# Projection of the fused loop two steps sooner; expert weights in two raw buffers, the first pair loaded stages ahead, the order of the experts written out

## The chip, the cores and the metric

One Trainium2 chip, one core of it. The metric is the device time of one execution in microseconds (us). The time shown is the median of three runs. Everything is float32.

## The reference

A small vision tower on 32 images of 3x128x128. Cut to what matters here:

```python
t = performer(unfold(x, 7, 4, 2), a1)          # 1024 patches of 147 per image
t = performer(unfold(image(t), 3, 2, 1), a2)   # 256 patches of 576 per image
h = unfold(image(t), 3, 2, 1) @ proj_w + proj_b  # 64 patches of 576 -> 192
h = concatenate([cls_tok, h])                  # 65 tokens x 32 images = 2080
h = h + attention(layernorm(h))
h = h + attention_with_affine_norm(h)
# first mixture: 8 experts, hidden 768, the best two of each token
logits = layernorm(h) @ gate_w.T + gate_b
h = h + sum_over_best_two(score * (gelu(t @ w1[e].T + b1[e]) @ w2[e].T + b2[e]))
h = h + state_space(layernorm(h))
# second mixture: 8 experts, hidden 469, the best one of each token
h = h + silu(x @ W1[e].T) * (x @ W2[e].T) @ W3[e].T
```

## The kernel before

The kernel is written by hand for each engine. Every stage is a block in which each engine runs its own list of instructions, and a new block begins when all engines have ended the last. Semaphores order the engines inside a block. All loads and stores of the parts spoken of here are issued by SP, in the order in which its code stands, so whatever stands behind a wait of SP waits too.

**The fused loop** (`tokens`, a block of its own) takes the 32 images two at a time: 16 items, `steps` = 16. The loop is a software pipeline: in iteration `t` every engine does a different phase for item `t`, `t-1`, `t-2` and so on. The steps of an item that matter here are these. SP `load(i)` fetches the patches, 12 DMAs (line 99). DVE normalises them (L1050), PE turns them and multiplies (L1250, L1259). After the attention and the small network DVE `finish(i)` adds the last piece (L1106) and SP `store(i)` writes the tokens to device memory, 4 DMAs (L950). The last unfold is done by reading them back: SP `reload(i)`, 6 DMAs (L961) into `PX[i % 2]`. PE `proj_turn(i)` transposes that (L1336), ACT (L1194) and DVE (L1112) copy it out, PE `proj_matmuls(i)` multiplies by the projection (L1347), DVE `proj_out(i)` copies the result (L1117), and SP `put(i)` writes it to `h0` (L966). Before, PE does `proj_turn` for item `t-7` and `proj_matmuls` for `t-8` in iteration `t`, so after the last item's own work five items are still to be projected.

**The expert stages** (`experts`, called once as `moe` with hidden 768 and two slots, once as `glu` with hidden 469 and one slot) have two blocks that matter: `route` and `tiles`. In `route` PE does four things. It transposes the weights of all 8 experts (`body(e)`: lines 2383 and 2388, 10 groups of transposes for `moe`, 12 for `glu`, copied out by ACT). It transposes the normalised rows and multiplies them by the gate (`norm.turn` with `logits`, L1827 and L2404). It does two matmuls that rank the tokens (L2415, L2416), when DVE has found the best experts. It does 20 matmuls for each slot that invert the assignment (L2423), when DVE has made `inlane` and `intile`. The raw weights arrive in two pairs of buffers (`raw1`, `raw2`), expert `e` in pair `e % 2`. SP loads expert `e` when all transposes of expert `e-2` are done. In `tiles` GpSimd gathers rows by the result, and PE begins with L2655.

Before, PE's order in `route` is: experts 0 and 1, gate, expert 2, rank, expert 3, experts 4 to 7 in a loop of pairs with run-time indices, then the matmuls of the slots. The two first loads are issued in the `route` block itself.

The stages around: `attention` ("at", then "fa"), `experts` ("moe"), `state_space` ("ssm"), `experts` ("glu"). In the first block of `attention` SP waits for its weights and then tells PE (`s_b`); in that of `state_space` it does so with `s_c`.

Of the kernel before, what the change touches and what calls it, by code (L numbers as in the profile page):

```python
# [875 lines left out]
def tokens(nc, later, dst, h0, cls):  # L876
# [10 lines left out]
    with ExitStack() as ctx:  # L887
# [52 lines left out]
        def _(sp):  # L940
# [88 lines left out]
        def _(dve):  # L1029
# [89 lines left out]
            for t in range(steps + 9):  # L1119
# [10 lines left out]
                if live(t - 9):  # L1130
                    proj_out(t - 9)
# [8 lines left out]
                if live(t - 8):  # L1140
                    proj_tail(t - 8)

        @block.scalar
        def _(act):
# [51 lines left out]
            for t in range(steps + 6):  # L1196
# [20 lines left out]
                if live(t - 6):  # L1217
                    proj_keep(t - 6)

        @block.tensor  # L1220
        def _(pe):
            def turn(i, k):
# [8 lines left out]
                elif k == 2:  # L1231
                    wait(pe, s["gelu"], upto(i - 2))
                    if not 0 < i - 2 <= steps:
                        wait(pe, s["pth"], upto(i - 6))
                        wait(pe, s["th2"], upto(i))
# [71 lines left out]
            def mlp1(i):  # L1307
                wait(pe, s["pth"], upto(i - 3))
                if not 0 < i - 3 <= steps:
                    wait(pe, s["th2"], upto(i + 3))  # L1310
                    wait(pe, s["gelu"], upto(i))
# [3 lines left out]
            def mlp2(i):  # L1315
                wait(pe, s["pt5"], upto(i - 3))
                if not 0 < i - 3 <= steps:
                    wait(pe, s["po"], upto(i - 4))
                    wait(pe, s["fin"], upto(i))
# [5 lines left out]
            def proj_turn(i):  # L1325
                wait(pe, s["th2"], upto(i + 7))
                if not 0 < i + 7 <= steps:
                    wait(pe, s["gelu"], upto(i + 4))
                    wait(pe, s["pth"], upto(i))
                wait(pe, s["po"], upto(i))  # L1330
                if not 0 < i <= steps:
                    wait(pe, s["fin"], upto(i + 4))
                    wait(pe, s["pt5"], upto(i))
# [5 lines left out]
            def proj_matmuls(i):  # L1339
                wait(pe, s["fin"], upto(i + 5))  # L1340
                if not 0 < i + 5 <= steps:
# [8 lines left out]
            for t in range(steps + 8):  # L1350
                if live(t - 8):
                    proj_matmuls(t - 8)
# [5 lines left out]
                if live(t - 7):  # L1358
                    proj_turn(t - 7)
# [44 lines left out]
def attention(nc, name, src, raw, rows, known, stats, w, second):  # L1404
# [4 lines left out]
    with ExitStack() as ctx:  # L1409
# [12 lines left out]
        with ExitStack() as ctx2:  # L1422
# [15 lines left out]
            def _(sp):  # L1438
# [9 lines left out]
                if second:  # L1448
# [5 lines left out]
                    n += 4  # L1454
                sp.wait_ge(s_w, 16 * n)
# [392 lines left out]
def state_space(nc, name, rows, known, stats, gains, bandc, w):  # L1848
# [18 lines left out]
    with ExitStack() as ctx:  # L1867
# [9 lines left out]
        with ExitStack() as ctx2:  # L1877
# [27 lines left out]
            def _(sp):  # L1905
# [19 lines left out]
                n += 5  # L1925
                sp.wait_ge(s_w, 16 * n)
# [287 lines left out]
def experts(nc, name, rows, base, h_out, known, stats, xs, ys, w, gated):  # L2214
# [14 lines left out]
    with ExitStack() as ctx:  # L2229
# [12 lines left out]
        with ExitStack() as ctx2:  # L2242
# [44 lines left out]
            raw1 = [s2.sbuf(f"raw1{p}", [PARTS, parts1, nft, DIM]) for p in range(2)]  # L2287
            raw2 = [s2.sbuf(f"raw2{p}", [HALF, 2, hidden]) for p in range(2)]
            s_in = [s2.sem(f"in{p}") for p in range(2)]
# [13 lines left out]
            ndma = (parts1 * (2 if left else 1)) + 1  # L2303

            def first_experts(body):
                body(0, 0)
                body(1, 1)

            def other_experts(eng, body, between=None):

                body(2, 0)
                if between:
                    between()
                body(3, 1)
                with eng.Fori(4, EXPERTS - 1, 2) as e:
                    body(e, 0)
                    body(e + 1, 1)
# [4 lines left out]
            def _(sp):  # L2322
# [4 lines left out]
                def body(e, p):  # L2327
                    wait(sp, s_t, njobs * (e - 1))
                    sp.sem_inc(s_gate, 1)
                    for part in range(parts1):  # L2330
                        frm = w["w1"][part]
                        sp.dma_start(raw1[p][:, part, 0:whole, :], dram(frm, e * (hidden * DIM), [(DIM, PARTS), (PARTS * DIM, whole), (1, DIM)])).then_inc(s_in[p], 16)
                        if left:
                            sp.dma_start(raw1[p][0:left, part, whole, :], dram(frm, e * (hidden * DIM) + whole * PARTS * DIM, [(DIM, left), (1, DIM)])).then_inc(s_in[p], 16)
                    sp.dma_start(raw2[p][:], dram(w["w2"], e * (hidden * DIM), [(hidden, HALF), (HALF * hidden, 2), (1, hidden)])).then_inc(s_in[p], 16)

                first_experts(body)
# [5 lines left out]
                sp.dma_start(dram(xs, 0, [(XW, 1), (1, XW)]), zeros[:]).then_inc(s_keep, 16)  # L2343
                sp.wait_ge(norm.normed, NTILE)
# [3 lines left out]
                other_experts(sp, body)  # L2348
# [25 lines left out]
            def _(pe):  # L2374
                def body(e, p):
                    pe.wait_ge(s_in[p], 16 * ndma * (e - p + 2) // 2 if isinstance(e, int) else (e - p) * (8 * ndma) + 16 * ndma)
                    for n, (kind, a, kb, ts) in enumerate(jobs):
# [3 lines left out]
                        if kind == 1:  # L2381
                            for f, (c0, k) in enumerate(ts):
                                last = nc.tensor.transpose(ps[0:HALF, b + PARTS * f:b + PARTS * f + k],
                                                           raw1[p][0:k, a, c0 // PARTS, HALF * kb:HALF * kb + HALF], ident[0:k, 0:k])
# [512 lines left out]
```

## Time and profile before

| what | before |
|---|---|
| median of 3 runs | 2009.88 us (2008.68 to 2012.89) |
| the profiled execution | 2009.32 us, of which the span from first to last instruction is 2006.9 us |
| PE busy | 1636.0 us (82%) |
| DVE, ACT, GpSimd busy | 1071.4, 772.4, 736.1 us |
| mean granted clock of PE | 0.894 of full |
| bytes moved by DMA | 158.12 MB, mean 79 GB/s |

PE is the engine with the most work, so the first question for any stage is when PE sits idle and what ends its wait. Times of a view are counted from the start of the span. A timeline row gives the start, the duration, the engine and line, what is written from what, how many instructions are merged, and in brackets how long the engine had been idle and which instruction or DMA ended that. "SPq" is the issue of DMAs by SP; its duration is the time that SP needs to issue, not the transfer.

### The profile page before, as it was taken

The numbers are of one execution on the slowest core, as the hardware profiler recorded it, in microseconds if no ns is written. First come the engines' busy times: TensorE is split into PE (matmuls) and PEld (weight loads), VectorE is DVE, ScalarE is ACT, GpSimd is POOL, SyncE is SP. The second block draws the span as 40 slices with busy tenths as digits, with TensorE's granted clock in tenths as the row PEclk, the third lists the DMA queues.
The fourth block names the chain that finished last, engine by engine and source line by source line (L and its number), as shares of the span: only waits on it lengthen the run. The fifth ranks groups of instructions, "written<-read, shape, count | busy, mean of one in ns | idle before, by whom it ended". The sixth has DMA issues, their size and how long they took to land. (4 is left out here: it accounts for less than half of the span.)

```text
span 2006.9 us, 34947 instructions
## 1 busy us (share of the span) xinstructions
PE 1636.0 (82%) x11223; PEld 1273.1 (63%) x11224; DVE 1071.4 (53%) x3226; ACT 772.4 (38%) x1433; POOL 736.1 (37%) x680
## 2 busy tenths in 40 slices
PE   3889999959999849877977879998299477756997
PEld 2567777648888736665766779997277233355564
DVE  2689888857777322576175512221610599932332
ACT  0567777714555321453153421111245433223010
POOL 2557667522222114223232013333200399910232
PEclk9999999979999859797888669999599799967999
DMA  3243343333333220000000645553400766544111
GB/s 65 47 93 74 80 81 73 75 83 85 109 108 88 49 61 1 1 2 12 1 2 14 183 125 155 156 152 85 91 1 1 175 160 160 135 120 124 47 48 27
DMA packets 219419, 158.12 MB, mean 79 GB/s; under 512 B 116583, under 2 KB 196405, under 8 KB 218795
## 3 DMA queue, kind: packets, MB, share of 16 engines
q1 hardware_dynamic: 206405, 141.18, 28.6%
q0 software_dynamic: 6528, 14.19, 2.5%
q10 hardware_dynamic: 6374, 1.33, 0.4%
q8 instruction: 63, 1.03, 0.2%
q14 instruction: 49, 0.39, 0.1%
HBM read 106.05 MB, written 32.35 MB: 69 GB/s over the span
## 5 line engine op out<-in xcount | busy, mean ns | idle before, releaser
L2124 POOL TENSOR_TENSOR ssm_scan_prod<-ssm_scan_S,ssm_crep 128x1056 f32<-128x1056 f32 x48 | 159.5, 3322 | 145.7 <-DVE ssm_scan_S L2141 145.7
L1259 PE MATMUL a_psum<-a2w_W,a_hT 128*128 128x256 f32 (+1 forms) x640 | 149.2, 380 | 7.2 <-DVE a_z L1060 6.4
L755 PE MATMUL a_psum<-a_W,a_hT 126*128 126x256 f32 x512 | 134.7, 396 | 0.0
L1259 PEld LDWEIGHTS a_psum<-a2w_W,a_hT 128*128 128x128 f32 (+1 forms) x640 | 118.5, 190 | 22.8 <-issue 8.7
L2165 PE MATMUL ssm_scan_psum<-ssm_ST,ssm_EW 112*128 112x512 f32 (+1 forms) x288 | 106.2, 507 | 24.4 <-PEq L1877 20.8
L2682 PE MATMUL moe_tiles_psum<-moe_tiles_XT,moe_tiles_mine 96*128 96x128 f32 x960 | 118.5, 280 | 2.1 <-DMA moe_tiles_mine<-moe_W 2.1
L2682 PEld LDWEIGHTS moe_tiles_psum<-moe_tiles_XT,moe_tiles_mine 96*128 96x128 f32 x960 | 112.9, 194 | 4.9 <-DMA moe_tiles_mine<-moe_W 2.5
L2141 DVE TENSOR_TENSOR_SCAN ssm_scan_S<-ssm_scan_X,ssm_scan_psum 128x1056 f32<-128x1056 f32 x48 | 113.0, 2353 | 5.6 <-ACT ssm_scan_psum L2153 1.3
L2165 PEld LDWEIGHTS ssm_scan_psum<-ssm_ST,ssm_EW 112*128 112x128 f32 x288 | 52.5, 196 | 93.1 <-issue 70.1
L755 PEld LDWEIGHTS a_psum<-a_W,a_hT 126*128 126x128 f32 x512 | 90.5, 192 | 30.5 <-issue 21.8
L543 POOL TENSOR_TENSOR a_rstd<-a_rstd,a_mhalf 128x8 f32<-128x8 f32 x64 | 105.2, 1643 | 5.0
L2729 ACT ACTIVATE moe_tiles_GT<-moe_tiles_psum 128x512 f32<-128x512 f32 x80 | 39.1, 490 | 160.3 <-PE moe_tiles_psum L2682 160.3
L2774 DVE TENSOR_TENSOR moe_tiles_Y<-moe_tiles_psum,moe_B 128x192 f32<-128x192 f32 x40 | 14.3, 358 | 156.6 <-PE moe_tiles_psum L2666 156.6
L2153 ACT ACTIVATE ssm_scan_psum<-ssm_scan_psum 128x1056 f32<-128x1056 f32 x48 | 49.7, 1035 | 121.6 <-PE ssm_scan_psum L2165 121.6
L2709 PE MATMUL glu_tiles_psum<-glu_W,glu_tiles_XT 96*128 x192 | 85.0, 587 | 6.4 <-DVE glu_tiles_XT L2759 6.1
L2637 POOL DMA_INDIRECT ys<-moe_tiles_Y,moe_target x40 | 39.5, 988 | 128.5 <-DVE moe_tiles_Y L2774 125.6
L2666 PE MATMUL moe_tiles_psum<-moe_W,moe_tiles_GT 128*128 x480 | 84.5, 326 | 0.0
L2021 PE MATMUL ssm_mlp_psum<-ssm_mlp_xT,ssm_mlp_W 96*128 96x260 f32 (+3 forms) x352 | 80.8, 388 | 1.7 <-ACT ssm_mlp_hid L2063 1.1
L2666 PEld LDWEIGHTS moe_tiles_psum<-moe_W,moe_tiles_GT 128*128 128x128 f32 x480 | 77.1, 190 | 0.0
L563 POOL TENSOR_TENSOR a_yb<-a_y,a_b 128x512 f32<-128x512 f32 x32 | 40.9, 1278 | 97.6 <-DVE a_O L638 97.6
L2021 PEld LDWEIGHTS ssm_mlp_psum<-ssm_mlp_xT,ssm_mlp_W 96*128 96x128 f32 (+3 forms) x352 | 66.0, 188 | 15.4 <-ACT ssm_mlp_hid L2063 1.5
L1017 POOL TENSOR_TENSOR a_yb<-a_y,a2w_b 128x256 f32<-128x256 f32 x16 | 11.6, 726 | 173.4 <-DVE a_O L1106 162.6
(640 smaller groups left out, 3911.7 us busy)
## 6 DMA issues: line engine op xcount, KB each, us to landing
ssm_scan_grep<-gains SPq DMA_DIRECT2D x48, 528.0 KB, 4.8
moe_tiles_mine<-moe_W SPq DMA_DIRECT2D x40, 576.0 KB, 3.9
a2w_X<-t SPq DMA_DIRECT2D x192, 96.0 KB
moe_route_raw<-in_L_ffn_w SPq DMA_DIRECT2D x16, 576.0 KB
t<-a_O SPq DMA_DIRECT2D x128, 64.0 KB, 1.8
xrows<-in_x SPq DMA_DIRECT2D x30, 192.0 KB
a_X<-xrows SPq DMA_DIRECT2D x60, 91.9 KB
a_PX<-t SPq DMA_DIRECT2D x96, 48.0 KB
```

Source lines behind the costliest of these rows:

```text
L543: nc.gpsimd.tensor_tensor(out[:], out[:], mhalf[:], ALU.pow).then_inc(s[done], 1)
L563: nc.gpsimd.tensor_tensor(yb[:], y[:], spread(b2[:], 1, tiles), ALU.add).then_inc(s["yb"], 1)
L755: last = nc.tensor.matmul(KQ[q][:, j, :], hT[0:MAIN, q, PARTS * j:PARTS * j + PARTS], W[0:MAIN, :], start=False, stop=True)
L1259: last = nc.tensor.matmul(KQ[:, j, :], hT[i % 2][0:rows, k, PARTS * j:PARTS * j + PARTS], W[0:rows, k, :], start=(k == 0), stop=(k == 4))
L2021: last = nc.tensor.matmul(ps[0:rows_, (n % 4) * BANK:(n % 4) * BANK + GROUP], W1[0:k, kb, c0:c0 + rows_], xT[0:k, kb, GROUP * g:GROUP * g ...
L2124: nc.gpsimd.tensor_tensor(prod[n % 2][:], S[n % 2][:], crep[:, cols], ALU.mult).then_inc(s_prod, 1)
L2141: nc.vector.tensor_tensor_scan(S[n % 2][:], X[n % 2][:], E[n % 2], 0.0, ALU.add, ALU.mult).then_inc(s_scan, 1)
L2153: nc.scalar.activation(E[n % 2], E[n % 2], ACT.Exp).then_inc(s_coef, 1)
L2165: last = nc.tensor.matmul(E[n % 2][:, a:b], EW[:, j, :], ST[:, j // (NCH // 2), HCOLS * h + a:HCOLS * h + b], start=True, stop=True)
L2666: last = nc.tensor.matmul(made(p), GT[p][0:w_, f, :], W2[0:w_, f, bass.ds(e, 1), :].rearrange("p a c -> p (a c)"), start=(f == 0), stop=(f ...
L2682: last = nc.tensor.matmul(hidT(1 - p, f, 1), mine[q][0:HALF + kb, kb, PARTS * f:PARTS * f + PARTS], XT[1 - p][0:HALF + kb, kb, :], start=( ...
L2709: last = nc.tensor.matmul(hid(c), XT[p][0:k, kb, :], W1[0:k, kb, bass.ds(e, 1), cut * c:cut * c + cut].rearrange("p a c -> p (a c)"), star ...
```

## The change

Three things. In the fused loop the projection's phases stand two iterations earlier on every engine (PE `proj_turn(t-5)` and `proj_matmuls(t-6)`, ACT and DVE likewise), and SP's order in an iteration is now store, load, reload, put. The waits that protect shared PSUM banks are renumbered by two. The raw buffers of the experts become an object that lives across stages (`RawExperts`, depth 2): the first two experts' loads are issued in the first block of `attention` "at" and of `state_space`, ahead of SP's wait for that block's own weights. In `route` the loop is written out, and the order on PE is expert 0, gate, experts 1 and 2, rank, experts 3 to 5, slots, experts 6 and 7. Two more scopes with a clean-up of semaphores at their end enclose the stages.

```diff
-            for t in range(steps + 11):
-                if live(t - 9):
-                    reload(t - 9)
-                if live(t - 11):
-                    put(t - 11)
-                if live(t - 7):
-                    store(t - 7)
+            for t in range(steps + 9):
+                if live(t - 6):
+                    store(t - 6)
                 if live(t):
                     load(t)
+                if live(t - 6):
+                    reload(t - 6)
+                if live(t - 9):
+                    put(t - 9)
...
-            for t in range(steps + 8):
-                if live(t - 8):
-                    proj_matmuls(t - 8)
+            for t in range(steps + 6):
+                if live(t - 6):
+                    proj_matmuls(t - 6)
...
-                if live(t - 7):
-                    proj_turn(t - 7)
+                if live(t - 5):
+                    proj_turn(t - 5)
...
+                fetch(sp)
                 sp.wait_ge(s_w, 16 * n)
                 sp.sem_inc(s_c, 1)
...
+class RawExperts:
+    def __init__(self, nc, ctx, name, w, gated, depth):
...
+        self.first = [st.sbuf(f"first{p}", [PARTS, self.parts, nft, DIM]) for p in range(depth)]
+        self.second = [st.sbuf(f"second{p}", [HALF, 2, self.hidden]) for p in range(depth)]
+        self.s_in = [st.sem(f"in{p}") for p in range(depth)]
...
+    def arrived(self, eng, e):
+        eng.wait_ge(self.s_in[e % self.depth], 16 * self.ndma * (e // self.depth + 1))
...
-                first_experts(body)
+                def refill(e):
+                    sp.wait_ge(s_t, njobs * (e - depth + 1))
+                    early.load(sp, e)
...
                 sp.dma_start(dram(xs, 0, [(XW, 1), (1, XW)]), zeros[:]).then_inc(s_keep, 16)
+                refill(depth)
                 sp.wait_ge(norm.normed, NTILE)
...
-                other_experts(sp, body)
+                for e in range(depth + 1, EXPERTS):
+                    refill(e)
...
-                first_experts(body)
+                body(0)
                 pe.wait_ge(s_gts, 1)
...
-                other_experts(pe, body, rank)
-
+                for e in (1, 2):
+                    body(e)
+                rank()
+                for e in (3, 4, 5):
+                    body(e)
                 for k in range(slots):
...
                 last.then_inc(s_inv, 1)
+                for e in (6, 7):
+                    body(e)
```

How the order changes, at three places. First PE at the end of the fused loop, from the last item's small network (L1322) on; `a2_PX0` and `a2_PX1` are the two reload buffers. Before:

```order
L1322 MATMUL a2_psum<-a2w_w2,a2_G 128x128 x2
L1347 MATMUL a2_psum<-a2w_PW,a2_PXT 128x192 x5
L1336 MATMUL a2_psum<-a2w_ident,a2_PX0 128x128 x4
L1336 MATMUL a2_psum<-a2w_ident,a2_PX0 65x128
L1347 MATMUL a2_psum<-a2w_PW,a2_PXT 128x192 x5
L1336 MATMUL a2_psum<-a2w_ident,a2_PX1 128x128 x4
L1336 MATMUL a2_psum<-a2w_ident,a2_PX1 65x128
L1347 MATMUL a2_psum<-a2w_PW,a2_PXT 128x192 x5
```

Behind these rows the same three rows follow twice more, for the last two items. With the change the stretch from L1322 to the end of the block is exactly this:

```order
L1322 MATMUL a2_psum<-a2w_w2,a2_G 128x128 x2
L1347 MATMUL a2_psum<-a2w_PW,a2_PXT 128x192 x5
L1336 MATMUL a2_psum<-a2w_ident,a2_PX0 128x128 x4
L1336 MATMUL a2_psum<-a2w_ident,a2_PX0 65x128
L1347 MATMUL a2_psum<-a2w_PW,a2_PXT 128x192 x5
L1336 MATMUL a2_psum<-a2w_ident,a2_PX1 128x128 x4
L1336 MATMUL a2_psum<-a2w_ident,a2_PX1 65x128
L1347 MATMUL a2_psum<-a2w_PW,a2_PXT 128x192 x5
L887 UNCONDITIONAL_BRANCH
```

Three multiplications by the projection are left behind the last item's network where five were.

Second PE in the `route` block of `moe`, from the gate's weights to the fourth expert; L2383/L2388 (with the change L2395/L2400) are an expert's transposes. Before:

```order
L2394 MATMUL moe_route_psum<-moe_ident,moe_route_graw 97x8
L2383 MATMUL moe_route_psum<-moe_ident,moe_route_raw 96x128 x12
L2388 MATMUL moe_route_psum<-moe_ident,moe_route_raw 128x96 x12
L2383 MATMUL moe_route_psum<-moe_ident,moe_route_raw 96x128 x12
L2388 MATMUL moe_route_psum<-moe_ident,moe_route_raw 128x96 x12
L1827 MATMUL moe_route_psum<-moe_ident,moe_route_xn 96x104 x16
```

With the change, the same place, and then from the rank matmuls to the end of the block:

```order
L2406 MATMUL moe_route_psum<-moe_ident,moe_route_graw 97x8
L2395 MATMUL moe_route_psum<-moe_ident,moe_raw_first 96x128 x12
L2400 MATMUL moe_route_psum<-moe_ident,moe_raw_second 128x96 x12
L1829 MATMUL moe_route_psum<-moe_ident,moe_route_xn 96x104 x16
...
L2428 MATMUL moe_route_psum<-moe_route_both,moe_route_ones 104x160
...
L2438 MATMUL moe_route_psum<-moe_route_intile,moe_route_inlane 128x40 x20
L2438 MATMUL moe_route_psum<-moe_route_intile,moe_route_xT 128x40 x20
L2395 MATMUL moe_route_psum<-moe_ident,moe_raw_first 96x128 x12
L2400 MATMUL moe_route_psum<-moe_ident,moe_raw_second 128x96 x12
L2395 MATMUL moe_route_psum<-moe_ident,moe_raw_first 96x128 x12
L2400 MATMUL moe_route_psum<-moe_ident,moe_raw_second 128x96 x12
```

Expert 1 has moved from ahead of the gate to behind it, and experts 6 and 7 from ahead of the slots' matmuls to behind them. Between the rank's and the slots' matmuls stand experts 3, 4 and 5.

Third SP with the change, from the zero row of `xs` in the `route` block of `moe`:

```order
L2353 DMA xs<-moe_route_zeros 1x192
L2237 DMA moe_raw_first<-in_L_ffn_w 128x6x192
L2241 DMA moe_raw_second<-in_L_ffn_w 96x2x768
L2356 DMA xs<-moe_route_xn 104x20x192
L2237 DMA moe_raw_first<-in_L_ffn_w 128x6x192
L2241 DMA moe_raw_second<-in_L_ffn_w 96x2x768
```

Expert 2's load stands ahead of the store of the normalised rows, and expert 3's behind it; before, both stood behind it.

## Rows read from the trace of the kernel before

**Rows 1.** Timeline of PE and DVE at the end of the fused loop.

```profile
691.83 0.42 DVE L1106 TENSOR_TENSOR a_O<-a_psum,a_yb 128x256 f32<-128x256 f32 x1 [3.27 <-PE a_psum L1322]
...
692.31 3.57 PE L1347 MATMUL a_psum<-a2w_PW,a_PXT 128*128 128x192 f32 x10 [0.52 <-DVE a_O L1106]
...
698.71 3.54 PE L1347 MATMUL a_psum<-a2w_PW,a_PXT 128*128 128x192 f32 x10 [0.87 <-ACT a_PXT L1194]
```

**Rows 2.** Timeline of PE in the fused loop, early and in the middle.

```profile
479.59 2.40 PE L1259 MATMUL a_psum<-a2w_W,a_hT 128*128 128x256 f32 x10 [0.91 <-DVE a_z L1060]
...
493.88 2.40 PE L1259 MATMUL a_psum<-a2w_W,a_hT 128*128 128x256 f32 x10 [0.91 <-DVE a_z L1060]
...
619.21 0.74 PE L1336 MATMUL a_psum<-a2w_ident,a_PX 128*128 128x128 f32 x5 [0.16 <-issue]
```

**Rows 3.** Timeline of SP's DMA issues in the middle of the fused loop.

```profile
595.26 3.68 SPq L961 DMA_DIRECT2D a_PX<-t  x6
...
610.92 3.68 SPq L961 DMA_DIRECT2D a_PX<-t  x6
...
615.23 2.44 SPq L950 DMA_DIRECT2D t<-a_O  x4
```

**Rows 4.** Busy table of one microsecond: PE, PEld, DVE, ACT, POOL, clock, DMA share, GB/s.

```profile
619.00:620.00 1.00, 0.84 (x8) 0.80 (x7) 1.00 (x6) 0.22 (x2) 0.00 (x0) 1.00 0.05 11
```

**Rows 5.** Waits of SP in the fused loop: total, times, longest.

```profile
SPq L983 <- DMA h<-a_PO: 3.4, 1, 3.4
```

**Rows 6.** Timeline of PE in the route block of moe.

```profile
1106.60 2.80 PE L2383 MATMUL moe_route_psum<-moe_ident,moe_route_raw 128*96 128x128 f32 x12 [4.79 <-DMA moe_route_raw<-in_L_ffn_w]
...
1132.75 2.77 PE L2383 MATMUL moe_route_psum<-moe_ident,moe_route_raw 128*96 128x128 f32 x12
...
1146.27 2.79 PE L2383 MATMUL moe_route_psum<-moe_ident,moe_route_raw 128*96 128x128 f32 x12 [5.05 <-DMA moe_route_raw<-in_L_ffn_w]
...
1150.77 1.50 PE L2383 MATMUL moe_route_psum<-moe_ident,moe_route_raw 128*96 128x128 f32 x12
...
1158.23 2.79 PE L2383 MATMUL moe_route_psum<-moe_ident,moe_route_raw 128*96 128x128 f32 x12 [4.44 <-DMA moe_route_raw<-in_L_ffn_w]
...
1184.90 0.66 PE L2655 MATMUL moe_tiles_psum<-moe_ident,moe_tiles_X 128*96 128x128 f32 x2 [5.32 <-DMA moe_tiles_X<-xs,moe_source]
```

**Rows 7.** Timeline of SP: a moe load, a glu load, a blocked glu load.

```profile
1151.35 0.39 SPq L2332 DMA_DIRECT2D moe_route_raw<-in_L_ffn_w  x1
...
1791.69 8.74 SPq L2332 DMA_DIRECT2D glu_route_raw<-in_L_ffn_W  x1
...
1817.48 0.41 SPq L2332 DMA_DIRECT2D glu_route_raw<-in_L_ffn_W  x1
```

**Rows 8.** Timeline of DVE in moe's route: the second slot's last operation.

```profile
1151.62 2.82 DVE L2496 TENSOR_TENSOR moe_route_xT<-moe_route_low,moe_route_lane 104x2560 f32<-104x2560 f32 x1
```

**Rows 9.** Timeline of PE in the route block of glu.

```profile
1785.36 3.36 PE L2383 MATMUL glu_route_psum<-glu_ident,glu_route_raw 128*96 128x128 f32 x16 [6.51 <-DMA glu_route_raw<-in_L_ffn_W]
...
1812.85 3.36 PE L2383 MATMUL glu_route_psum<-glu_ident,glu_route_raw 128*96 128x128 f32 x16 [2.04 <-DMA glu_route_raw<-in_L_ffn_W]
...
1825.94 3.36 PE L2383 MATMUL glu_route_psum<-glu_ident,glu_route_raw 128*96 128x128 f32 x16 [5.36 <-DMA glu_route_raw<-in_L_ffn_W]
...
1838.98 3.36 PE L2383 MATMUL glu_route_psum<-glu_ident,glu_route_raw 128*96 128x128 f32 x16 [5.66 <-DMA glu_route_raw<-in_L_ffn_W]
...
1856.45 0.66 PE L2655 MATMUL glu_tiles_psum<-glu_ident,glu_tiles_X 128*96 128x128 f32 x2 [4.89 <-DMA glu_tiles_X<-xs,glu_source]
```

**Rows 10.** Timeline of the first block of ssm: SP's last load, PE's first use.

```profile
1443.23 0.39 SPq L1924 DMA_DIRECT2D ssm_mlp_Db<-in_L_attn_D_param  x1
...
1447.30 5.68 PE L2021 MATMUL ssm_mlp_psum<-ssm_mlp_xT,ssm_mlp_W 96*128 96x260 f32 x16 [0.59 <-ACT ssm_mlp_xT L1845]
...
1454.07 16.11 PE L2021 MATMUL ssm_mlp_psum<-ssm_mlp_xT,ssm_mlp_W 96*128 96x260 f32 x72 [1.09 <-ACT ssm_mlp_hid L2063]
```

**Rows 11.** Timeline of DVE: the first instruction of glu's route block.

```profile
1776.69 0.19 DVE L1390 TENSOR_TENSOR glu_route_norm_tmp<-stats_b 104x20 f32<-104x20 f32 x1 [0.98 <-PEq L2878]
```

More of the change, by code:

```diff
@@ L1117, in proj_out @@
                 nc.vector.tensor_copy(PO[i % 2][:], PM).then_inc(s["po"], 1)
-            for t in range(steps + 9):
+            for t in range(steps + 7):
                 if live(t - 4):
@@ L1194, in proj_keep @@
                 nc.scalar.copy(PXT[:, 0:4, :].rearrange("p k c -> p (k c)"), bank(0)).then_inc(s["pth"], 1)
-            for t in range(steps + 6):
+            for t in range(steps + 4):
                 if live(t - 2):
@@ L1307, in mlp1 @@
             def mlp1(i):
-                wait(pe, s["pth"], upto(i - 3))
-                if not 0 < i - 3 <= steps:
+                wait(pe, s["pth"], upto(i - 1))
+                if not 0 < i - 1 <= steps:
                     wait(pe, s["th2"], upto(i + 3))
@@ L1315, in mlp2 @@
             def mlp2(i):
-                wait(pe, s["pt5"], upto(i - 3))
-                if not 0 < i - 3 <= steps:
-                    wait(pe, s["po"], upto(i - 4))
+                wait(pe, s["pt5"], upto(i - 1))
+                if not 0 < i - 1 <= steps:
+                    wait(pe, s["po"], upto(i - 2))
                     wait(pe, s["fin"], upto(i))
@@ L1339, in proj_matmuls @@
             def proj_matmuls(i):
-                wait(pe, s["fin"], upto(i + 5))
-                if not 0 < i + 5 <= steps:
+                wait(pe, s["fin"], upto(i + 3))
+                if not 0 < i + 3 <= steps:
                     wait(pe, s["pt5"], upto(i + 1))
@@ L1401, with attention @@
 HEADS = 12
-def attention(nc, name, src, raw, rows, known, stats, w, second):
+def attention(nc, name, src, raw, rows, known, stats, w, second, fetch=None):
     HG = 6
@@ L2302, in experts @@
             nbanks = njobs // 2
[L2303 to L2317, printed above, removed]
+            depth = early.depth
             block = ctx2.enter_context(nc.Block())
@@ L2870, in tower, with fetch @@
             nc.sbuf_tensor("h_b", [TILE, NTILE, DIM], F32) as h_b:
-        with nc.sbuf_tensor("h_a", [TILE, NTILE, DIM], F32) as h_a:
+        with nc.sbuf_tensor("h_a", [TILE, NTILE, DIM], F32) as h_a, nc.cleanup_on_exit(), ExitStack() as ctx:
+            early = RawExperts(nc, ctx, "moe_raw", moe, False, 2)
+            def fetch(sp):
+                for e in range(early.depth):
+                    early.load(sp, e)
             with nc.cleanup_on_exit():
-                attention(nc, "at", h0, None, h_a, None, stats_a, first, False)
+                attention(nc, "at", h0, None, h_a, None, stats_a, first, False, fetch)
             with nc.cleanup_on_exit():
@@ L2876, in tower, with fetch_late @@
             with nc.cleanup_on_exit():
-                experts(nc, "moe", h_b, h_a, None, stats_b, stats_a, xs, ys, moe, False)
-        with nc.cleanup_on_exit():
-            state_space(nc, "ssm", h_b, stats_a, stats_b, gains, bandc, under("L1_attn_", ssm_names))
-        with nc.cleanup_on_exit():
-            experts(nc, "glu", h_b, None, out, stats_b, None, xs, ys, glu, True)
+                experts(nc, "moe", h_b, h_a, None, stats_b, stats_a, xs, ys, moe, False, early)
+        with nc.cleanup_on_exit(), ExitStack() as ctx:
+            late = RawExperts(nc, ctx, "glu_raw", glu, True, 2)
+            def fetch_late(sp):
+                for e in range(late.depth):
+                    late.load(sp, e)
+            with nc.cleanup_on_exit():
+                state_space(nc, "ssm", h_b, stats_a, stats_b, gains, bandc, under("L1_attn_", ssm_names), fetch_late)
+            with nc.cleanup_on_exit():
+                experts(nc, "glu", h_b, None, out, stats_b, None, xs, ys, glu, True, late)
 def kernel(**inputs):
```

77 lines of the change are left out of this document (41 added, 36 removed).

## The prediction

> **What bounds the kernel now.** The table by engine says that PE is busy for 1636.0 of 2006.9 us and DVE, next, for 1071.4. So I read where PE idles and what ends the idle time: first the timelines of the three places that the diff touches, then SP's issues beside them. Inside the fused loop's steady part PE waits once a step, 0.91 us for `a_z` [rows 2], and at the end for its own chain: multiply, copy out, transpose, copy out, multiply, one item every 698.71 - 692.31 = 6.40 us [rows 1]. In the route blocks PE waits for raw weights: 4.79, 5.05 and 4.44 us in moe [rows 6], 6.51, 2.04, 5.36 and 5.66 us in glu [rows 9]. That is 14.3 + 19.6 = 33.9 us, all of it on PE's path, since the gather that starts `tiles` needs the last slot, and the slot stands behind the experts. All sums below are made against the profiled execution, 2009.3 us, which is 0.03% under the median of 2009.88.
>
> **Fused loop.** Before, five items are projected behind the last network, with the change three. Two periods go: 2 x 6.40 = -12.8 us [rows 1]. They are not free: the projection's phases now run in two more full steps. A step without them takes 493.88 - 479.59 = 14.29 us [rows 2], one with them 610.92 - 595.26 = 15.66 us [rows 3]; 2 x 1.37 = +2.7 us. That is less than the work added, since it partly fills the 0.91 us wait.
>
> The price of being earlier is the margin of the data. An item's tokens must be stored, land, be read back and land before its transposes. In the steady part the reload's issue ends at 610.92 + 3.68 = 614.60 and PE's transposes stand at 619.21 [rows 2, 3]: 4.6 us for landing. How long does landing take? The store issued from 615.23 to 617.67 [rows 3] shows the DMA engines still at a share of 0.05 in the slice from 619 to 620 [rows 4], so some 1.6 us behind the last issue; the longest that SP ever waited for a `put` to land is 3.4 us [rows 5]. I take 1.6, the transfer nearest in kind, with 3.4 as upper bound. Both fit into 4.6, which even leaves 1.2 us for SP's turn to slip. For the last item: DVE's finish ends at 692.25, store 2.44, landing 1.6, reload 3.68, landing 1.6, so ready at 701.6; PE reaches its transposes no sooner than 698.71 + 3.54 = 702.25 [rows 1, 3]. With 3.4 twice it would be 705.2, and the items ahead queue up in SP by as much again: 5 to 6 us lost of the 10. I allow +0.8. The loop gives **-9.3** (-4 to -10.5).
>
> **moe's route.** Start of expert 0's transposes if its data is there: 1106.60 - 4.79 = 1101.81. The durations: the first expert behind a wait takes 1150.77 - 1146.27 = 4.5 us, a pair 1158.23 - 4.44 - 1146.27 = 7.52, so the second 3.0. From 1106.60 to 1132.75 stand experts 0, 1 and the gate; without expert 1's 3.0 it is 23.15 [all rows 6]. A load takes from SP's issue to PE's first transpose 1158.23 - 1151.35 = 6.9 us in moe [rows 6, 7], and 1825.94 - 1817.48 = 8.46 in glu [rows 7, 9]. Now step by step. The gate ends at 1101.81 + 23.15 = 1125.0; expert 1 to 1129.5, expert 2 (its load was issued behind expert 0, long past) to 1132.5. The rank costs 1146.27 - 5.05 - 1132.75 - 7.52 = 0.95, to 1133.4. Expert 3's load is issued behind expert 1, so it is there at 1129.5 + 8.46 = 1138.0: PE waits 4.5 us. Expert 3 to 1142.5, expert 4 to 1145.5. Expert 5's load is issued at 1142.5, there at 1151.0: a wait of 5.5. Expert 5 to 1155.5. Slots, experts 6 and 7 and the way to `tiles` took 1184.90 - 5.32 - 1158.23 = 21.35 before. So the block's PE work ends at 1176.9 where it ended at 1179.6: -2.7; with 6.9 for a load, -5.9. Two of the three waits only move. Against this, experts 6 and 7 behind the slots cover DVE's last work on the sources, and a slot that waits would cost: DVE ends the second slot's input at 1151.62 + 2.82 = 1154.4 before [rows 8], and the rank comes some 5 us sooner now, so it is ready by 1149.4, ahead of 1155.5. I take **-4.0** (-2.7 to -6.4, the last with 0.5 of DVE's tail hidden).
>
> **glu's route,** the same way [rows 9]. Start 1785.36 - 6.51 = 1778.85. Experts 0 and 1 and the gate lasted 1812.85 - 2.04 - 1785.36 = 25.45, so 22.45 without expert 1: to 1801.3. A pair is 1838.98 - 5.66 - 1825.94 = 7.38, which I split as 4.4 and 3.0 as in moe, and the rank 1825.94 - 5.36 - 1812.85 - 7.38 = 0.35. Experts 1 and 2 to 1808.7, rank to 1809.1. Expert 3 is issued at 1805.7, there at 1814.2 (a wait of 5.1), to 1818.6; expert 4 to 1821.6; expert 5 there at 1827.0 (5.4), to 1831.4. The rest was 1856.45 - 4.89 - 1838.98 = 12.6, with 0.4 for expert 7's load 1844.4. Before, 1851.6: -7.2. Up to -9 if transposes behind the dense slots run at the full clock (second expert 3.0, first 4.5: 1.5) and DVE's last work is hidden. I take **-8.0**.
>
> **Costs.** Two more scopes with a clean-up: a boundary shows 0.98 us of idle DVE now, whole [rows 11], so each extra one lies between 0 and 0.98; half, +1.0 for both. The fetch in ssm: ten issues at 0.39 to 0.5 us behind SP's last load at 1443.23 [rows 10], so PE is told at 1447.5 to 1448.6 instead of starting at 1447.30; PE stalls once more at 1454.07 for ACT's `hid` (1.09) [rows 10], which swallows most of it: +0.3 (0 to 1.3). The fetch in "at" is four issues, 2 us, behind loads that PE does not wait for in that order: nothing; without this cover 2 us. Together **+1.3**.
>
> **Sum.** -9.3 - 4.0 - 8.0 + 1.3 = -20.0, so 2009.3 - 20.0 = **1989.3 us**.
>
> **A rule against the written-out code.** In moe a pair inside the loop with run-time indices costs 7.52 us, and the two experts around the rank 8.47 with 0.95 of them outside the pair [rows 6]: branches show no stall, so the written-out code earns nothing in my sum. The Trainium skill, "Runtime: NRT & Kernel Launch", section "Instruction fetch mechanics", says that a taken branch whose target is not in the current window forces a fetch, and that kernels prefer full unrolling for it. It gives no figure. By it the sum would be lower by an unknown amount, which rival (a) stands for.
>
> **The rivals.**
> (a) Loads take 6.9 in both routes: moe gives 5.9, glu with 2 x 1.56 less waiting 8.0 + 3.1 = 11.1, the loop 9.3, costs 1.3: -25.0, or 1984.3. Code without branches may add a microsecond: **1983**. For it: moe's own row [rows 7]. Against: the glu row, with five DMAs per expert where moe has two.  0.10.
> (b) The waits in the routes only move: expert 3's and 5's loads come later than 8.46, since SP's store of the normalised rows or its queue stands ahead. Both routes together give 4 instead of 12: **1997.5**. For it: one glu issue lasts 8.74 us [rows 7]. 0.13.
> (c) That same row as a price of the fetches: if SP is stuck on a full queue in ssm or "at", ten issues there would last some 17 us instead of 5 and the block's start waits: +12 to +14, **2003**. Against: in rows 10 SP issues at 0.39 us. 0.08.
> (d) The last items' data is late, 3.4 us for each landing: 5 to 6 lost, **1995**. 0.05.
> (e) The other side: the reload's data is late in every step. There are 11 full steps with a projection. If landing takes 4.6 + x, each step is x longer; the loop's gain of 9.3 and the routes' 10.7 are gone at 11x = 20, x = 1.8, which means a landing of 6.4 us, and at 7 us the time is **2015**. The mechanism needs nearly double the longest landing seen [rows 5]. For it: the store now stands ahead of 12 loads whose packets share the queues. 0.04.
> Forecast 0.60 with its own range of 1984 to 1996.
>
> **How the numbers follow.** Time 1989.3, the likeliest case. The range: (a) ends it below, 1981 with moe, glu and loop all at their better bounds (-10.5, -6.4, -11, 0 for the costs: 1981.4); above it takes in (b) and (d) to 2000 and leaves out (c) and (e), 0.12, and some tail below. A measurement tells 0.2%, 4 us, from no change. Same: half of (c), where SP is stuck a little longer, 0.04; slower: (e), 0.04; faster 0.92.
>
> **What would show each step right or wrong.** Three `L1347` groups at half clock behind the last network, 6.4 us apart, and the loop's block shorter by 9 to 10 us; no wait of PE for a DMA on `a_PX` in the steady part: a wait there at each step is (e), at the last two items (d). In the routes the first wait for weights gone, waits of 4 to 6 us ahead of experts 3 and 5, none ahead of 1, 2, 4, and none for `inlane` ahead of the slots. In ssm's first block PE's first group starts no later than a microsecond after before. Wrong would make it: weights waiting in "at" or ssm, a load that takes over 10 us, or a block between the touched ones that becomes longer though its instructions are the same.

## The result and the profile after

| what | before | changed |
|---|---|---|
| median of 20 runs | 2008.66 us (1995.78 to 2017.06) | 2000.2 us (1988.15 to 2010.94) |
| the profiled execution | 2009.32 us, span 2006.9 | 1992.39 us, span 1990.7 |
| ratio of the runs | | 0.9953, interval 0.9935 to 0.9971 |
| mean granted clock of the profiled execution | 0.894 | 0.896 |

The change is worth 9.4 us of 2009 (5.8 to 13), faster as forecast, but half of the 20.0 that were forecast, and the median lies 0.2 us above the range's end. The two profiled executions are 16.9 us apart where the medians are 8.5 apart. So the profiles tell where time goes in a stage, and not what the change is worth on the whole; that is read from three sets of runs of the changed kernel: this one, e1 and e9.

**The end of the fused loop.** Timeline of PE in the changed kernel:

```profile
702.39 3.57 PE L1347 MATMUL a_psum<-a2w_PW,a_PXT 128*128 128x192 f32 x10 [0.52 <-DVE a_O L1106]
706.61 1.30 PE L1336 MATMUL a_psum<-a2w_ident,a_PX 128*128 128x128 f32 x5 [0.65 <-DVE a_PO L1117]
708.78 3.54 PE L1347 MATMUL a_psum<-a2w_PW,a_PXT 128*128 128x192 f32 x10 [0.87 <-ACT a_PXT L1194]
714.86 1.30 PE L1336 MATMUL a_psum<-a2w_ident,a_PX 128*128 128x128 f32 x5 [2.54 <-DVE a_PO L1117]
717.04 3.54 PE L1347 MATMUL a_psum<-a2w_PW,a_PXT 128*128 128x192 f32 x10 [0.87 <-ACT a_PXT L1194]
```

There are three `L1347` groups behind the last network, where [rows 1] belong to a chain of five. The first period is 708.78 - 702.39 = 6.39 us, as forecast. The second is 8.26: PE waits 2.54 us for DVE's copy into `PO`, not 0.65. What does DVE wait for? Its timeline and SP's, same kernel:

```profile
714.25 0.36 DVE L1117 COPY a_PO<-a_psum 128x192 f32<-128x192 f32 x1 [6.01 <-DMA h<-a_PO]
```

```profile
702.36 2.44 SPq L950 DMA_DIRECT2D t<-a_O  x4
706.11 3.72 SPq L961 DMA_DIRECT2D a_PX<-t  x6
709.88 11.61 SPq L966 DMA_DIRECT2D h<-a_PO  x4
```

DVE waits 6.01 us for a `put`. A `put` must have landed before the copy for the item two later, since there are two `PO` buffers. That `put` is issued at 709.88, right behind the last reload. Its data was ready from 696.24, the end of the copy two before, but ahead of it on SP stood the last item's store, which waits for DVE's `finish` (702.33), and then the reload, which waits for that store to land. In the kernel before, the same copy never waited for a `put`. DVE's waits there, from 400 to 735 us:

```profile
DVE a_PO L1117 <- PE a_psum L1347: 25.2, 8, 4.1
```
 The same wait is in the steady part of the changed kernel, PE and DVE:

```profile
573.46 0.61 PE L1322 MATMUL a_psum<-a2w_w,a_G 128*128 128x128 f32 x4
...
580.54 0.74 PE L1336 MATMUL a_psum<-a2w_ident,a_PX 128*128 128x128 f32 x5 [1.23 <-issue]
...
590.19 0.61 PE L1322 MATMUL a_psum<-a2w_w,a_G 128*128 128x128 f32 x4
```

```profile
580.09 0.36 DVE L1117 COPY a_PO<-a_psum 128x192 f32<-128x192 f32 x1 [0.98 <-DMA h<-a_PO]
```

This step takes 590.19 - 573.46 = 16.73 us where one with a projection took 15.66 [rows 3]. The releaser reads "issue", and only DVE's row names the DMA. No row names a wait for the reload on `a_PX`, and e4 and e11 below, where the reload stays where it is, have no step above 15.66: the reload's data was never late.

**The route blocks.** Timeline of PE in moe's:

```profile
1096.96 0.38 PE L2406 MATMUL moe_route_psum<-moe_ident,moe_route_graw 8*96 8x8 f32 x2 [5.59 <-DMA moe_route_graw<-in_L_ffn_gate_b]
1097.27 2.79 PE L2395 MATMUL moe_route_psum<-moe_ident,moe_raw_first 128*96 128x128 f32 x12
...
1118.04 2.77 PE L2395 MATMUL moe_route_psum<-moe_ident,moe_raw_first 128*96 128x128 f32 x12
...
1128.96 2.80 PE L2395 MATMUL moe_route_psum<-moe_ident,moe_raw_first 128*96 128x128 f32 x12 [3.63 <-DMA moe_raw_second<-in_L_ffn_w]
...
1134.03 2.79 PE L2395 MATMUL moe_route_psum<-moe_ident,moe_raw_first 128*96 128x128 f32 x12 [0.35 <-DMA moe_raw_second<-in_L_ffn_w]
...
1140.42 1.82 PE L2395 MATMUL moe_route_psum<-moe_ident,moe_raw_first 128*96 128x128 f32 x12 [1.94 <-DMA moe_raw_second<-in_L_ffn_w]
...
1143.95 8.64 PE L2438 MATMUL moe_route_psum<-moe_route_intile,moe_route_inlane 104*128 104x40 f32 x40
1152.40 8.73 PE L2438 MATMUL moe_route_psum<-moe_route_intile,moe_route_xT 104*128 104x40 f32 x40
...
1174.13 0.66 PE L2671 MATMUL moe_tiles_psum<-moe_ident,moe_tiles_X 128*96 128x128 f32 x2 [5.82 <-DMA moe_tiles_X<-xs,moe_source]
```

The first expert waits for nothing, where [rows 6] show 4.79. (The 5.59 us of the first row are the wait for the gate's weights at the start of the block, 5.55 before.) The waits ahead of experts 3, 4 and 5 are 3.63 + 0.35 + 1.94 = 5.9 us, where 4.5 and 5.5, and none ahead of 4, were forecast. The slots' matmuls wait for nothing. In glu's:

```profile
1769.55 3.36 PE L2395 MATMUL glu_route_psum<-glu_ident,glu_raw_first 128*96 128x128 f32 x16
...
1802.98 3.36 PE L2395 MATMUL glu_route_psum<-glu_ident,glu_raw_first 128*96 128x128 f32 x16 [4.87 <-DMA glu_raw_second<-in_L_ffn_W]
...
1815.41 3.36 PE L2395 MATMUL glu_route_psum<-glu_ident,glu_raw_first 128*96 128x128 f32 x16 [5.16 <-DMA glu_raw_second<-in_L_ffn_W]
...
1839.86 0.66 PE L2671 MATMUL glu_tiles_psum<-glu_ident,glu_tiles_X 128*96 128x128 f32 x2 [4.57 <-DMA glu_tiles_X<-xs,glu_source]
```

Two waits, ahead of experts 3 and 5, of 4.87 and 5.16 us; forecast were 5.1 and 5.4. In ssm's first block PE starts 1.6 us later, behind the fetch:

```profile
1440.74 9.51 PE L2024 MATMUL ssm_mlp_psum<-ssm_mlp_xT,ssm_mlp_W 96*128 96x260 f32 x32 [2.19 <-SPq L1930]
```

In [rows 10] that group waited 0.59 and a later one 1.09, which is gone here.

**All stretches.** The table gives the length of stretches between PE's first instructions of the blocks, in us, read from the timelines of profiled executions. "Loop" is from the first L1322 to at's first block; "moe route" and "glu route" go to the first L2655 (L2671) of `tiles`; "moe tiles" to ssm's first block; "ssm first" to its scan.

| kernel | loop | moe route | moe tiles | ssm first | glu route |
|---|---|---|---|---|---|
| before | 264.99 | 83.46 | 253.45 | 138.53 | 77.98 |
| before again (e5) | 264.50 | 83.00 | 253.40 | 138.45 | 78.53 |
| changed | 260.33 | 77.17 | 256.06 | 139.26 | 70.62 |
| changed again (e1) | 260.32 | 70.87 | 255.17 | 139.50 | 69.38 |
| changed, third (e9) | 259.15 | 74.30 | 255.49 | 139.24 | 70.00 |
| loop's part alone (e2) | 258.72 | 83.41 | 253.44 | 138.55 | 78.61 |
| experts' part alone (e3) | 264.99 | 77.55 | 255.17 | 139.33 | 68.28 |
| put first (e4) | 255.81 | 71.37 | 254.46 | 140.15 | 70.50 |
| put first again (e10) | 256.07 | 81.79 | 254.74 | 140.31 | 69.20 |
| put before reload (e11) | 256.03 | 74.68 | 254.73 | 139.57 | 67.51 |
| two experts ahead (e6) | 255.88 | 74.09 | 253.79 | 139.31 | 68.92 |
| old order, fetched (e7) | 256.18 | 76.82 | 253.95 | 139.50 | 76.14 |
| fetch in route (e8) | 255.73 | 81.91 | 255.09 | 138.35 | 73.91 |
| best (e12) | 256.19 | 75.16 | 255.97 | 138.10 | 70.70 |

The loop's column falls into three groups within about 1.6 us. moe's route does not: the changed kernel took 77.17, 70.87 and 74.30 with the same code, and the kernel with the put first, whose route is the same again, 71.37 and 81.79.

### The profile page after: what moved, and what is told of

Same layout as the page of the kernel before. It is cut to its first block and busy times, and to the rows that moved or that the text cites. A ratio compares the mean times of both kernels' runs of the same rounds, so it can differ in the third digit from the quotient of the medians.

```text
span 1990.7 us, 34671 instructions
## 1 busy us (share of the span) xinstructions
PE 1636.8 (82%) x11223; PEld 1275.7 (64%) x11224; DVE 1073.0 (54%) x3226; ACT 772.7 (39%) x1433; POOL 735.2 (37%) x680
```

## The experiments

All ratios are to the kernel before, with their intervals. Runs of one kernel spread by 10 us either way. Over 219 runs the time falls by 1.44 us for each 0.001 of the mean granted clock, with 2.8 us left as scatter (a straight line with one constant for each set of runs, fitted by me; "at equal clock" below means that line read at 0.893, where before stands at 2009.6). Such a comparison leaves out whatever an edit does to the clock itself.

**e1, the changed kernel again.** No edit.

> The changed kernel once more, to see what of the difference between the two profiles is the stages' own. The local theory: the change is the sum of its stages, about -18 us (loop -5, moe's route -6.3, glu's route -7.4, costs under 1), whatever the run; then the ratio is 0.991 and each of the three stages shows again what the first profile showed, within 1 us. The clock theory: the stages show the same, but the median moves only some -9 us (ratio 0.995), and the mean granted clock is about 0.002 lower than before's 0.894, with the loss in stages whose instructions are the same.

Measured 0.9917 (0.9885 to 0.9949), median 1994.91. The loop did show what the first profile showed; glu's route was 1.2 us shorter and moe's 6.3. The mean clock of its 11 runs was 0.8945, of the first 20 runs 0.8919, of 81 runs of before 0.8923. It isn't lower with the change, so the clock theory falls. Where most of the 6.3 us come from, the slots' matmuls show (the trace counts the 20 matmuls of a slot as 40):

```profile
1144.18 4.58 PE L2438 MATMUL moe_route_psum<-moe_route_intile,moe_route_inlane 104*128 104x40 f32 x40
1148.59 7.93 PE L2438 MATMUL moe_route_psum<-moe_route_intile,moe_route_xT 104*128 104x40 f32 x40
```

The same group took 4.58 us here and 8.64 above; both slots together took 12.15 us at a mean granted clock of 0.72, and 16.98 at 0.50 above. The clock has two levels, 1.2 and 2.4 GHz, and how much of this group runs at which is different in each execution of the same code.

**e2, the loop's part alone; e3, the experts' part alone.** The file before, with the changed half above or below `attention`.

> The kernel before with the fused loop's part of the change alone. By the sum of stages as read from the two profiles the loop gives -4 to -5 us of the -9.3 that were forecast, ratio 0.9978; by the forecast's own term -9.3, 0.9954. If the loop gives nothing because its drain ends at the same time as before, as the first pair of profiles shows it (720.5 against 721.1), the ratio is 1.000.

> The kernel before with the experts' part alone (raw buffers, fetches ahead, written-out order). By the sum of stages -13.7 + 1 = -12.7 us, ratio 0.9937. If the clock gives part of it back, -5 to -9 us, 0.9955 to 0.9975, with a lower mean clock than the run of the kernel before.

Measured 0.9978 (0.9947 to 1.0009) and 0.9945 (0.9914 to 0.9976). The loop's stretch is 6 us shorter and the run 4 us by the medians, 2.4 at equal clock; the experts give -9 us at equal clock, -11 by the ratio. On one chip the parts sum to 0.9923, both together gave 0.9917: within the intervals they add.

**e4, the put first.** On the changed kernel:

```diff
+                if live(t - 9):
+                    put(t - 9)
                 if live(t - 6):
                     store(t - 6)
                 if live(t):
                     load(t)
                 if live(t - 6):
                     reload(t - 6)
-                if live(t - 9):
-                    put(t - 9)
```

> The changed kernel, in which SP's put(t-9) stands first in the iteration instead of last. Theory: in the changed kernel the put waits behind twelve loads and, at the end, behind the reload's own wait for its store; DVE's next copy into the same PO buffer waits for it (7.4 us in four waits) and PE's transposes behind that (1.2 in single steps, 2.5 in the drain). With the put first these waits go: DVE waits for no put, the loop from the first L1322 to the last L1347 is 3 to 5 us shorter than in the changed kernel, ratio 0.002 lower. The rival: the late steps come from the store and reload standing ahead; then the waits stay and only their releaser changes (a_PX), and the time is the same.

Measured 0.9881 (0.9838 to 0.9924), median 1988.74. The end of its loop, PE:

```profile
700.27 3.57 PE L1347 MATMUL a_psum<-a2w_PW,a_PXT 128*128 128x192 f32 x10 [0.52 <-DVE a_O L1106]
704.49 1.30 PE L1336 MATMUL a_psum<-a2w_ident,a_PX 128*128 128x128 f32 x5 [0.65 <-DVE a_PO L1117]
706.66 3.54 PE L1347 MATMUL a_psum<-a2w_PW,a_PXT 128*128 128x192 f32 x10 [0.87 <-ACT a_PXT L1194]
710.86 1.30 PE L1336 MATMUL a_psum<-a2w_ident,a_PX 128*128 128x128 f32 x5 [0.65 <-DVE a_PO L1117]
713.03 3.54 PE L1347 MATMUL a_psum<-a2w_PW,a_PXT 128*128 128x192 f32 x10 [0.87 <-ACT a_PXT L1194]
```

Both periods are 6.4 us, and no wait of DVE for a `put` is left. The stretch is 255.81, 9 us under before: the -9.3 that the prediction gave the loop. Putting the `put` first gives back the missing 4.5. Waits of DVE in the changed kernel, for comparison:

```profile
DVE a_PO L1117 <- PE a_psum L1347: 13.2, 5, 4.1
DVE a_PO L1117 <- DMA h<-a_PO: 7.4, 4, 6.0
```

and with the put first:

```profile
DVE a_PO L1117 <- PE a_psum L1347: 16.6, 6, 4.1
```

**e5, the kernel before again.** No edit.

> The kernel before once more, to see how much of a difference between two profiles is no difference between kernels. If the stages are constant, each stretch is within 1 us of the first profile of before, and the first network of the fused loop (L1322) starts at 477 again. The rival, from the kernels with and without the loop's part, where that matmul starts at 481 to 482: the clock falls at different places from run to run, then it starts 3 to 5 us off in this kernel too, and a pair of profiles can be 5 to 10 us apart with nothing changed. Ratio 1.000.

Measured 1.002 (0.9988 to 1.0053). The first L1322 starts at 480.00, not 477.19, and the stretch of at's images is 96.50 against 91.25, with nothing changed: the rival held, nearly in its size. The columns of the table agree within 0.6 us, and that is why they can be used, all but moe's route, which differs by 10 us between e4 and e10.

**e6, two experts ahead of the gate.** On the kernel with the put first, PE (ACT likewise):

```diff
                 body(0)
+                body(1)
                 pe.wait_ge(s_gts, 1)
...
-                for e in (1, 2):
-                    body(e)
+                body(2)
                 rank()
```

> On the kernel with the put first: expert 1 ahead of the gate again, on PE and ACT, everything else as in the changed kernel. The gate then covers the loads of experts 2 and 3 at once. Theory: a wait for weights is left ahead of expert 4 alone (about 5 us in each route) where the changed kernel has two or three (6.0 in moe, 10.0 to 11.6 in glu), but the rank comes 3 us later; the routes are 1 to 5 us shorter each, ratio 0.002 lower than with the put first. The rival: DVE's slots come later with the rank, and PE waits for inlane ahead of the slots what it saved on weights; same time.

Measured 0.9893 (0.9846 to 0.994), median 1984.56. That is not lower than the 0.9881 of the put first; at equal clock it is 1988.2, some 5 us under it. In moe the waits shrink from 5.9 to 2.07 + 0.64 = 2.7 us, but its route of 74.09 lies between the two of the put first, 71.37 and 81.79. In glu two waits stay, not one:

```profile
1786.88 3.34 PE L2395 MATMUL glu_route_psum<-glu_ident,glu_raw_first 128*96 128x128 f32 x16
...
1796.16 3.36 PE L2395 MATMUL glu_route_psum<-glu_ident,glu_raw_first 128*96 128x128 f32 x16 [4.35 <-DMA glu_raw_second<-in_L_ffn_W]
...
1808.13 3.22 PE L2395 MATMUL glu_route_psum<-glu_ident,glu_raw_first 128*96 128x128 f32 x16 [4.46 <-DMA glu_raw_second<-in_L_ffn_W]
```

The first is ahead of expert 3, whose buffer is free before the gate. SP shows why:

```profile
1769.81 0.41 SPq L2356 DMA_DIRECT2D xs<-glu_route_xn  x1
1770.27 5.62 SPq L2358 DMA_DIRECT2D xs<-h_b  x1
1775.93 8.41 SPq L2237 DMA_DIRECT2D glu_raw_first<-in_L_ffn_W  x1
```

The load stands behind two stores to `xs` and takes 8.41 us to issue, as the one of 8.74 us in [rows 7]. Expert 3's load ahead of those stores was not tried.

**e7, the old order with the weights fetched ahead.** As e6, and experts 6 and 7 ahead of the slots.

> On the kernel with the put first: PE's and ACT's order as before the change (0, 1, gate, 2, rank, 3 to 7, slots), with the weights still fetched ahead. It tells the order's share from the fetch's. Theory: the fetch alone takes the first wait away, 4.8 in moe and 6.5 in glu, and the two later waits of 5 stay in each route; so the order of the changed kernel is worth little in moe and one wait of 5 us less the exposed weights in glu, and this kernel is 0 to 5 us slower than with the put first. If the order is what gives the gain, it is 10 us slower.

**e8, the fetch back in the route block.** On the kernel with the put first: both `fetch(sp)` calls out, and in `route`

```diff
+                for e in range(depth):
+                    early.load(sp, e)
```

> On the kernel with the put first: both first loads of each mixture are issued in the route block again, order on PE as in the changed kernel. Theory: PE waits again 4.8 and 6.5 us at the first expert, the costs in ssm (PE starts 1.6 us late behind the ten issues) go away, and with the queue then later for expert 2 nothing else changes: 9 to 10 us slower than with the put first, ratio 0.005 higher. The rival: with the order changed the first wait is short, since expert 1 is needed only behind the gate; then 4 us slower.

Measured: e7 0.9928 (0.9898 to 0.9959), e8 0.9974 (0.9942 to 1.0006), against 0.9881 and 0.9883 for the put first on two other chips. At equal clock they are 1994.4, 1999.1 and about 1993. So the old order is 1.4 us slower at equal clock and 9 by the ratios, which does not tell the 0 to 5 expected from the rival's 10. The old order costs glu's route some 6 us (76.14 against 69.20 to 70.50) and moe's nothing that can be told from its own spread. The fetch back in the route brings the first waits back, in e8:

```profile
1100.19 2.79 PE L2397 MATMUL moe_route_psum<-moe_ident,moe_raw_first 128*96 128x128 f32 x12 [5.29 <-DMA moe_raw_second<-in_L_ffn_w]
...
1775.95 3.36 PE L2397 MATMUL glu_route_psum<-glu_ident,glu_raw_first 128*96 128x128 f32 x16 [6.02 <-DMA glu_raw_second<-in_L_ffn_W]
```

It costs 6 us at equal clock, some 13 by the medians and 18 by the ratios; the 9 to 10 expected lie within that. The rival, a short first wait, falls.

**e9, the changed kernel a third time, and e10, the put first again, on one chip.**

> The changed kernel a third time, on one chip with the three below. Two sets of runs of it gave -8.7 us (0.9953) and -16.5 us (0.9917). The stretches of two profiles sum to -15 to -18, part of it from where the clock falls. If the stages' sum holds everywhere, this set gives 0.991 to 0.993; if the first set is the typical one, 0.995. The stretch of the loop from the first L1322 to the first transpose of at's first block is 260.3 us again (before: 265.0 and 264.5).

> The kernel with the put first, beside the changed kernel on the same chip. Theory: the stretch of the loop is 255.8 us again, 4.5 less than the changed kernel's, and the median 4 to 6 us lower. If the put's wait were covered by other waits in most runs, the medians are within 2 us.

Measured 0.9934 (0.9903 to 0.9964) and 0.9883 (0.9848 to 0.9919), medians 1995.19 and 1989.49: 5.7 us apart, as expected, and 4.0 at equal clock. e9 lies just above the 0.991 to 0.993 of its first theory. The loop's stretch is 259.15 and 256.07.

**e11, the put between load and reload.** On the changed kernel:

```diff
+                if live(t - 9):
+                    put(t - 9)
                 if live(t - 6):
                     reload(t - 6)
-                if live(t - 9):
-                    put(t - 9)
```

> The changed kernel with SP's order store, load, put, reload, so that the put stands behind the twelve loads but ahead of the reload and of its wait for the store. It tells the two parts of the delay apart. If the loads delay the put in the steady part (1.6 us over four steps) and the reload's wait at the end (2.5 and more), then steps of 15.9 to 16.7 us stay, though shorter, and the wait of DVE for the put at the end is gone: the stretch is 257 to 258 us. If the loads are the whole cause it stays at 260; if the reload is, it is 255.8.

Measured 0.9907 (0.9878 to 0.9937). The stretch is 256.03 and every full step 15.66 again, so the twelve loads, which I held for part of the cause, are none of it: moving ahead of the reload alone is enough.

**e12, the put first, two experts ahead, ssm's fetch behind the signal.** On e6:

```diff
-                fetch(sp)
                 sp.wait_ge(s_w, 16 * n)
                 sp.sem_inc(s_c, 1)
+                fetch(sp)
```

> The put first, expert 1 ahead of the gate, and the fetch in ssm moved behind SP's wait and signal s_c. PE's first multiply in ssm's first block waits 0.6 us for ACT as before the change, not 2.2 for SP, and the stretch of that block is 138.5 instead of 139.3 to 140.2; glu's first expert still waits for nothing. Against the kernel with the put first on the same chip 1 to 4 us faster; nothing if expert 1 ahead of the gate gives back with the rank what it saves.

Measured 0.9866 (0.9823 to 0.9909), median 1985.58, the lowest ratio of the study: 26 us under before, 10 under the changed kernel and 3.9 under the put first (e10) on the same chip, where 1 to 4 were expected. Its interval overlaps those of e4 and e10. PE in ssm's first block:

```profile
1435.52 10.79 PE L2024 MATMUL ssm_mlp_psum<-ssm_mlp_xT,ssm_mlp_W 96*128 96x260 f32 x33 [0.59 <-ACT ssm_mlp_xT L1847]
```

The wait is 0.59 us as in [rows 10], and the stretch 138.10.

## Why the prediction was wrong, and where it was right

**The step that failed** is the price of the loop's new SP order. The prediction looked at each moved step's own data, gave +0.8 for it, and nothing for any other step of SP. It never asked for the `put`, which the change moves from ahead of store and load to behind the reload, and named no one who waits for it. The copy into the same `PO` buffer waits, and PE behind that: 1.6 us spread over the full steps (15.92, 15.96 and 16.73 in place of 15.66) and 1.9 in the drain. Another 1.0 lies in the last item's step (9.94 us from one L1322 to the next, 8.90 in e4), but is no wait in this profile: the same matmuls of L1322 and L1347 took 1.01 and 3.57 us, at a mean clock of 0.51, where they took 0.68 and 2.86 in e4, at 0.66. In e9 that step takes 8.93 with L1347 at 1.89 us, and there it holds a wait for the `put` (3.58 us on DVE, 2.25 on PE). Why the clock differs is not shown. The loop gave -4.8 (mean of three profiles against two) where -9.3 was forecast; e4 and e11 give -8.9 and -8.7. The rest of that term stood: two periods of 6.4 and no late data for the reload, so that the +0.8 was not needed, and +3.2 in the steps where +2.7 was forecast (477.19 to 690.60 before, 481.93 to 698.56 in e4). With the `put` repaired, e4 and e10 lie 16 to 17.5 us under before at equal clock and 24 by their ratios, on either side of the forecast 20.0.

**glu's route** was right: -7.6, -8.9 and -8.3 read from the table against the mean of before, forecast -8.0, with the waits where they were put. **moe's route** was right in its mechanism, the first wait gone and the others a smaller sum, and too small in size: -6.1 to -12.4 against -4.0. The term that was mis-sized is the load. It was put at glu's 8.46 us, though moe's own row gave 6.9. In the changed kernel expert 3's load is issued at 1121.99 and used at 1128.96, 6.97 us, and expert 5's takes 6.71 (1133.71 to 1140.42), so the waits are 5.9 in place of 10.0; glu's two loads took 8.26 and 7.95. The rest is no firm gain: expert 0 and the gate took 20.8 us, from 1097.27 to expert 1 at 1118.04, where the sum had 23.15 (23.6 in e10), and each slot's matmuls vary by up to 4 us. With the same route e10 is only 1.4 under before.

**The costs.** ssm's fetch +0.8 (forecast +0.3, bounds 0 to 1.3), shown by e12, which takes it back; PE's start there, 1.6 us late, was past the microsecond that the prediction named. The fetch in "at" took 5.5 us to issue, from 734.48, where 2 were forecast, but the stretch of at's weights (61.6 to 62.3 us against 62.7 and 63.3) is no longer. Of the two scopes, for which +1.0 was forecast, the first ends between moe and ssm. DVE's first instruction of ssm, before and changed:

```profile
1435.56 0.19 DVE L1390 TENSOR_TENSOR ssm_mlp_norm_tmp<-stats_a 104x20 f32<-104x20 f32 x1 [1.11 <-PEq L2876]
1427.40 0.19 DVE L1390 TENSOR_TENSOR ssm_mlp_norm_tmp<-stats_a 104x20 f32<-104x20 f32 x1 [1.50 <-PEq L2887]
```

So that scope costs 0.39 us, in every profile that has it; the second stands at the program's end and cannot be told. The stretch from moe's tiles to ssm holds this and grew by 1.7 to 2.6 us. PE, near its start, waits for gathered rows more than the 0.52 us once before:

```profile
1206.58 0.42 PE L2671 MATMUL moe_tiles_psum<-moe_ident,moe_tiles_X 128*96 128x128 f32 x2 [1.57 <-DMA moe_tiles_X<-xs,moe_source]
...
1217.70 0.42 PE L2671 MATMUL moe_tiles_psum<-moe_ident,moe_tiles_X 128*96 128x128 f32 x2 [1.15 <-DMA moe_tiles_X<-xs,moe_source]
```

These early waits sum to 1.7 to 3.7 us in all profiles with the experts' part and to 0.4 to 0.9 in the three without. What delays the gather was not tested, and the stretch grew by only 0.4 to 0.6 in e6 and e7, which have such waits too, and by 2.5 in e12. It stays open.

**The sum.** -4.8, -9.1, -8.3, +2.1 and +0.8 from the mean stretches make -19.3. The sets of runs measured -9.4, about -17 and -13, and -11.9 at equal clock. So the stage sum is more than the medians give, and the profiled executions of the changed kernel were faster than their medians by 7.8, 10.5 and 3.6 us. So part of the sum lies in which executions were profiled. At equal clock the three sets stand at 1998.1, 1997.3 and 1997.6: what sets the first apart is its mean clock, 0.8919 against 0.8945 and 0.8941, as far as that line tells. Why it was lower isn't settled, and with it the size of the change between -9 and -17 us. By the medians, repairing the `put` is worth 5.7 to 6.2 us of the missing 3 to 11.

Of the rivals, (a) had loads of 6.9 us in both routes: that held in moe (6.97 and 6.71) and not in glu (8.26 and 7.95). (b), waits that only move, came out at none of its places: glu's waits were as forecast and moe's shorter. (c) did not occur: the ten issues in ssm took about 5 us, from 1435.54 to 1440.54. (d) and (e) did not occur: there is no wait on `a_PX`. The failed step is in none of them; (d) was nearest in size and place. How near the median came to the range's end, 0.2 us, says little: the three sets lie 5 us apart.

The Trainium skill, "Runtime: NRT & Kernel Launch", section "Instruction fetch mechanics", says that a taken branch to a target outside the current window forces a fetch before execution goes on; the prediction weighed it against the written-out code. No run here has the loop of pairs with the weights fetched ahead, so it is neither borne out nor refuted.

## What to carry to other kernels

When an in-order queue is reordered, list for every issue on it what it now stands behind and which engine needs its buffer back, outgoing stores too; a store that nobody reads is still waited for by the next writer of its source. Put an issue whose condition is long met ahead of one that waits. Cost an edit stage by stage, but check it with several profiles: the same matmuls can run another share of their time at the half clock in each execution, as the slots' did.

## What was unexpected

The first slot's 20 matmuls took 4.58, 5.54, 6.10, 6.65 and 8.64 us in different executions. With DVE waiting for a DMA, PE's row said only "issue": the true releaser stood one engine further. Mean granted clock and time of an execution go together, 1.44 us for each 0.001, so two kernels 10 us apart cannot be told by one profile each.
